# Rotary projection: fixed rows staged late, remainders on GpSimd, transposes moved behind the key products

## What was changed

- The fixed rows get another place: they are loaded into `rot[0][1]` and rounded into `parts[0][1]` (both first used by chunk 1) instead of the buffers of `p_terms`. Their load is issued after the rotary tables, and these after all rows of X. ScalarE rounds them, and VectorE takes their remainder, after chunk 0 has been split. VectorE's wait for the placed rows before the first `p_terms` goes; GpSimd waits for the rounding before it writes `rot` of chunk 1, and ScalarE for the placing before it writes `parts` of chunk 1.
- The remainder of the rotated rows (`lo_part`) goes from VectorE to GpSimd, after both combinations of a chunk.
- TensorE transposes the next chunk after the key products instead of between the query and the key products.
- ScalarE first takes a square root of a blank tile, which loads its table.
- The four semaphores of the normalisation are shared by the three blocks that use them, with offset counts.

```diff
-        fixed = terms[0][0:FIXED, 0:2, :]
-        fixed_hi = terms[0][0:FIXED, 2:4, :].bitcast(F32R)
-        fixed_lo = terms[1][0:PARITY * 2 * PAIRS, :, :].bitcast(F32R)
+        SLOPES = PARITY * 2 * PAIRS
+        fixed = rot[0][1][0:FIXED, :, :]
+        fixed_hi = parts[0][1][0:FIXED, :, :]
+        fixed_lo = parts[0][1][FIXED:FIXED + SLOPES, :, :]
...
             load_x(1)
-            sp.dma_start(fixed, consts["fixed_rows"].rearrange("r (n t) -> r n t", n=2)).then_inc(s_fixed, 16)
...
-            sp.dma_start(tables[:, :, :], consts["rotary"]).then_inc(s_const, 16)
             for g in range(2, LNG):
                 load_x(g)
+            sp.dma_start(tables[:, :, :], consts["rotary"]).then_inc(s_const, 16)
+            sp.dma_start(fixed, consts["fixed_rows"].rearrange("r (n t) -> r n t", n=2)).then_inc(s_fixed, 16)
...
+                    if c == 1:
+                        pool.wait_ge(s_rounded, 2)
                     for n, op in enumerate((ALU.subtract, ALU.add)[i:]):
                         pool.tensor_tensor(rot[i][c % 2][0:m, n, :], terms[i][0:m, 2 * n, :],
                                            terms[i][0:m, 2 * n + 1, :], op).then_inc(s_rot, 1)
+                for i in range(2):
+
+                    m = rows[i]
+                    pool.wait_ge(s_hi_part[i], c + 1)
+                    whole = rot[i][c % 2][0:m, :, :]
+                    pool.tensor_tensor(whole.bitcast(F32R), whole, parts[i][c % 2][0:m, :, :].bitcast(F32),
+                                       ALU.subtract).then_inc(s_lo_part[i], 1)
...
                 for i in range(2):
-                    if i == 1 and c + 1 < CHUNKS:
-                        turn_chunk(c + 1)
...
                     mm.then_inc(s_qk, 1)
+                if c + 1 < CHUNKS:
+                    turn_chunk(c + 1)
...
         @block.scalar
         def _(act):
-            act.wait_ge(s_fixed, 16)
-            act.copy(fixed_hi, fixed).then_inc(s_rounded, 1)
-            root(act, veps, sd, s_var, s_sd, 0)
+
+            act.wait_ge(s_blank, 1)
+            act.activation(blank[:, 1:2], blank[:, 0:1], ACT.Sqrt)
+            root(act, veps, sd, s_var, s_sd, normed, 0)
...
+                if c == 1 and i == 0:
+                    act.wait_ge(s_placed, 16 * 3 * PARITY)
                 act.copy(parts[i][c % 2][0:m, :, :], rot[i][c % 2][0:m, :, :]).then_inc(s_hi_part[i], 1)
...
             split_chunk(0)
-            root(act, veps, sd, s_var, s_sd, 1)
+            act.wait_ge(s_fixed, 16)
+            act.copy(fixed_hi, fixed).then_inc(s_rounded, 1)
+            root(act, veps, sd, s_var, s_sd, normed, 1)
...
         @block.vector
...
             normalise_group(0)
-            dve.wait_ge(s_rounded, 1)
-            dve.tensor_tensor(fixed_lo, fixed[0:PARITY * 2 * PAIRS], fixed_hi[0:PARITY * 2 * PAIRS].bitcast(F32),
-                              ALU.subtract).then_inc(s_rounded, 1)
...
             normalise_group(1)
+            dve.wait_ge(s_rounded, 1)
+            dve.tensor_tensor(fixed_lo, fixed[0:SLOPES], fixed_hi[0:SLOPES].bitcast(F32),
+                              ALU.subtract).then_inc(s_rounded, 1)
             dve.wait_ge(s_const, 16)
-            dve.wait_ge(s_placed, 16 * 3 * PARITY)
...
-                if c:
-                    lo_part(c - 1, 0)
                 if c + 1 < CHUNKS:
                     rest_chunk(c + 1)
                 if c < CHUNKS:
                     terms_of(c, 1)
-                if c:
-                    lo_part(c - 1, 1)
```

More of the change, by code:

```diff
@@ L40, with normalise @@
 LNT = TILES // LNG
-def normalise(dve, step, X, stats, mv, veps, sd, rstd, nwt, nmr, s_var, s_sd, s_nmr, g):
+def normalise(dve, step, X, stats, mv, veps, sd, rstd, nwt, nmr, s_var, s_sd, s_nmr, normed, g):
     a, b = g * LNT, (g + 1) * LNT
@@ L51, in normalise @@
     dve.tensor_scalar(veps[:, a:b], mv[:, a:b, 1], EPS, None, ALU.add).then_inc(s_var, 1)
-    dve.wait_ge(s_var, g + 1)
+    dve.wait_ge(s_var, normed + g + 1)
     step(dve.tensor_scalar(nwt[:, a:b], veps[:, a:b], -0.5, None, ALU.mult), False)
-    dve.wait_ge(s_sd, g + 1)
+    dve.wait_ge(s_sd, normed + g + 1)
     step(dve.reciprocal(rstd[:, a:b], sd[:, a:b]))
@@ L61, in normalise, with root, scale_row_tile, scale_rows @@
                              ALU.mult, ALU.mult).then_inc(s_nmr, 1)
-def root(act, veps, sd, s_var, s_sd, g):
-    act.wait_ge(s_var, g + 1)
+def root(act, veps, sd, s_var, s_sd, normed, g):
+    act.wait_ge(s_var, normed + g + 1)
     act.activation(sd[:, g * LNT:(g + 1) * LNT], veps[:, g * LNT:(g + 1) * LNT], ACT.Sqrt).then_inc(s_sd, 1)
-def scale_row_tile(act, X, rstd, nmr, xn, s_nmr, s_xn, t):
+def scale_row_tile(act, X, rstd, nmr, xn, s_nmr, s_xn, normed, t):
     if t % LNT == 0:
-        act.wait_ge(s_nmr, t // LNT + 1)
+        act.wait_ge(s_nmr, normed + t // LNT + 1)
     act.activation(xn[:, t, :], X[:, t, :], ACT.Identity, bias=nmr[:, t:t + 1],
                    scale=rstd[:, t:t + 1]).then_inc(s_xn, 1)
-def scale_rows(act, X, rstd, nmr, xn, s_nmr, s_xn, g):
+def scale_rows(act, X, rstd, nmr, xn, s_nmr, s_xn, normed, g):
     for t in range(g * LNT, (g + 1) * LNT):
-        scale_row_tile(act, X, rstd, nmr, xn, s_nmr, s_xn, t)
-def ffn(nc, X, x_dram, Wg, w1, w2, xn_dram, acc, consts, out_dram, tag):
+        scale_row_tile(act, X, rstd, nmr, xn, s_nmr, s_xn, normed, t)
+def ffn(nc, X, x_dram, Wg, w1, w2, xn_dram, acc, consts, out_dram, norm, tag):
     first = x_dram is not None
@@ L186, in ffn @@
         s_acc = sem("s_acc")
[L187 to L190, removed]
+        s_vec, s_var, s_sd, s_nmr, steps = norm
+        normed = LNG * ("a", "p", "b").index(tag)
         s_xn = sem("s_xn")
@@ L465, in copy_turned @@
                 act.copy(xt[:, t % NX, :], up[t % NX][:, 0:D]).then_inc(s_xt, 1)
-            root(act, veps, sd, s_var, s_sd, 0)
-            scale_rows(act, X, rstd, nmr, xn, s_nmr, s_xn, 0)
-            root(act, veps, sd, s_var, s_sd, 1)
+            root(act, veps, sd, s_var, s_sd, normed, 0)
+            scale_rows(act, X, rstd, nmr, xn, s_nmr, s_xn, normed, 0)
+            root(act, veps, sd, s_var, s_sd, normed, 1)
             for t in range(TILES):
@@ L474, in _ @@
                 if LNT <= ahead < TILES and t % LNT:
-                    scale_row_tile(act, X, rstd, nmr, xn, s_nmr, s_xn, ahead)
+                    scale_row_tile(act, X, rstd, nmr, xn, s_nmr, s_xn, normed, ahead)
                 if t % LNT == LNT - 1 and t + 1 < TILES:
-                    scale_row_tile(act, X, rstd, nmr, xn, s_nmr, s_xn, ahead + 1)
+                    scale_row_tile(act, X, rstd, nmr, xn, s_nmr, s_xn, normed, ahead + 1)
                     if ahead + 2 < TILES:
-                        root(act, veps, sd, s_var, s_sd, (ahead + 2) // LNT)
+                        root(act, veps, sd, s_var, s_sd, normed, (ahead + 2) // LNT)
                 if t % LNT == LNT - 1 and t // LNT - 1 in range(KD):
@@ L549, in _ @@
         def _(dve):
-            steps = [0]
             def step(ins, wait=True):
@@ L561, in _ @@
                     dve.wait_ge(s_x[g], 16)
-                normalise(dve, step, X, stats, mv, veps, sd, rstd, nwt, nmr, s_var, s_sd, s_nmr, g)
+                normalise(dve, step, X, stats, mv, veps, sd, rstd, nwt, nmr, s_var, s_sd, s_nmr, normed, g)
             def rest_w1(e, k):
@@ L713, with project @@
 LANES = (0, 64)
-def project(nc, X, x_dram, Wq, Wk, Wv, consts, held, q_dram, k_dram, qt, kt, v_all, loaded):
+def project(nc, X, x_dram, Wq, Wk, Wv, consts, held, q_dram, k_dram, qt, kt, v_all, loaded, norm):
     assert CT == LNT
@@ L743, in project @@
         tables = sb("p_tables", [P, 4, SEQ], F32)
+        blank = sb("p_blank_tile", [P, 2], F32)
         wraw = sb("p_wraw", [P, KD, NW], F32)
@@ L771, in project @@
         s_w = sem("p_w")
[L772 to L775, removed]
+        s_vec, s_var, s_sd, s_nmr, steps = norm
+        normed = LNG
         s_x = [sem(f"p_x{g}") for g in range(LNG)]
@@ L791, in project @@
         s_placed = sem("p_placed")
+        s_blank = sem("p_blank")
         s_vout = sem("p_vout")
@@ L923, in _ @@
         def _(act):
-            act.wait_ge(s_fixed, 16)
-            act.copy(fixed_hi, fixed).then_inc(s_rounded, 1)
-            root(act, veps, sd, s_var, s_sd, 0)
-            scale_rows(act, X, rstd, nmr, X, s_nmr, s_xn, 0)
+            act.wait_ge(s_blank, 1)
+            act.activation(blank[:, 1:2], blank[:, 0:1], ACT.Sqrt)
+            root(act, veps, sd, s_var, s_sd, normed, 0)
+            scale_rows(act, X, rstd, nmr, X, s_nmr, s_xn, normed, 0)
             act.wait_ge(s_w, 64)
@@ L956, in _ @@
             split_chunk(0)
-            root(act, veps, sd, s_var, s_sd, 1)
-            scale_rows(act, X, rstd, nmr, X, s_nmr, s_xn, 1)
+            act.wait_ge(s_fixed, 16)
+            act.copy(fixed_hi, fixed).then_inc(s_rounded, 1)
+            root(act, veps, sd, s_var, s_sd, normed, 1)
+            scale_rows(act, X, rstd, nmr, X, s_nmr, s_xn, normed, 1)
```

(17 more changed lines are left out.)

## What the kernel has to compute

```python
x = x + 0.5 * ffn(layernorm(x), Wg, w1, w2)           # 8 experts, top 2
x = x + attn(layernorm(x), Wq, Wk, Wv, Wo)
x = x + 0.5 * ffn(layernorm(x), Wg, w1, w2)

def attn(x, Wq, Wk, Wv, Wo):
    q, k, v = heads(x @ Wq), heads(x @ Wk), heads(x @ Wv)
    q, k = rope(q, cos, sin), rope(k, cos, sin)       # [x1*cos - x2*sin, x1*sin + x2*cos]
    scores = q @ k.T * HD ** -0.5 + slopes * minimum(pos_k - pos_q, 0)
    weights = softmax(where(pos_k > pos_q, -inf, scores))
    return concat_heads(weights @ v) @ Wo
```

## Where the time went without the edit

| what | us |
|---|---|
| median of three runs | 976.8 |
| the profiled execution | 978.71 |
| its span in the profile | 976.5 |
| first rows of `project` issued to load | 305.71 |
| first matmul of the projection itself | 323.62 |
| first rotary product (`p_terms`) | 337.82 |
| last load of group 2 issued | 389.59 |
| first work of `attend` | 392.46 |

### Profiler output for the unedited kernel

The page is one execution under the profiler, slowest core; times in us unless marked ns, Lnnn a source line. Parts: engine busy times, 40 slices in busy tenths (PEclk is TensorE's granted clock), DMA queues, the critical chain, the costliest instruction groups (busy, mean ns, idle before and its releaser), DMA issues. The chain is left out here.

```text
span 976.5 us, 18082 instructions
## 1 busy us (share of the span) xinstructions
PE 839.7 (86%) x6604; PEld 706.3 (72%) x6604; DVE 559.0 (57%) x1304; ACT 469.2 (48%) x1040; POOL 228.2 (23%) x186
## 2 busy tenths in 40 slices
PE   6379999999991583899999999987559999999994
PEld 6279999999991463555555555357549999999993
DVE  6754455444441483888898988027754654445540
ACT  6134455444441341046776777745324554444540
POOL 0135333454221042000000000000043344543323
PEclk9999999999996787569999999987569999999997
DMA  9315454455315428422221200003624434544314
GB/s 316 119 49 135 125 118 89 93 140 130 69 22 153 94 97 225 88 51 51 51 47 36 70 2 3 2 1 97 248 54 115 116 92 97 140 128 120 80 22 113
DMA packets 61177, 92.76 MB, mean 95 GB/s; under 512 B 8376, under 2 KB 49976, under 8 KB 60152
## 3 DMA queue, kind: packets, MB, share of 16 engines
q1 hardware_dynamic: 45768, 71.12, 24.1%
q0 software_dynamic: 15360, 20.98, 13.0%
HBM read 68.62 MB, written 27.53 MB: 98 GB/s over the span
## 5 line engine op out<-in xcount | busy, mean ns | idle before, releaser
L1351 ACT ACTIVATE a_probs<-a_score 128x512 f32<-128x512 f32 (+1 forms) x256 | 126.1, 578 | 59.9 <-PE a_score L1221 45.5
L1377 DVE TENSOR_REDUCE a_piecemax<-a_ring 128x1 f32<-128x512 f32 (+1 forms) x256 | 149.0, 649 | 4.6 <-PE a_ring L1233 2.5
L1233 PE MATMUL a_ring<-kt,qt 50*128 50x512 f32 (+3 forms) x384 | 127.7, 448 | 19.1 <-PEq L725 17.1
L668 DVE SCALAR_TENSOR_TENSOR hlo_a<-up_a,hhi_a 128x320 fp32r<-128x320 f32 x128 | 63.0, 492 | 75.5 <-ACT hhi_a L510 72.5
L668 DVE SCALAR_TENSOR_TENSOR hlo_b<-up_b,hhi_b 128x320 fp32r<-128x320 f32 x128 | 63.0, 492 | 75.4 <-ACT hhi_b L510 72.4
L1252 PE MATMUL a_score<-qt,kt 52*128 52x512 f32 (+1 forms) x256 | 101.1, 467 | 4.8 <-ACT a_probs L1351 3.7
L322 POOL DMA_INDIRECT accumulated<-ysb_b,row_out_b x40 | 62.8, 1570 | 129.3 <-ACT ysb_b L518 105.2
L322 POOL DMA_INDIRECT accumulated<-ysb_a,row_out_a x40 | 62.7, 1567 | 129.5 <-ACT ysb_a L518 105.3
L433 PE MATMUL down_a<-w2hi_a,hhi_a 128*128 128x256 f32 x320 | 92.2, 288 | 0.0
L433 PE MATMUL down_b<-w2hi_b,hhi_b 128*128 128x256 f32 x320 | 92.2, 288 | 0.0
L1233 PEld LDWEIGHTS a_ring<-kt,qt 50*128 50x128 f32 x384 | 70.6, 209 | 28.4 <-issue 17.4
(11 more groups left out here) (270 smaller groups left out, 2046.4 us busy)
## 6 DMA issues: line engine op xcount, KB each, us to landing
w1raw_a<-in_L_ffn_w SPq DMA_DIRECT2D x8, 1024.0 KB, 6.0
w2raw_a<-in_L_ffn_w SPq DMA_DIRECT2D x8, 1024.0 KB, 5.2
w1raw_b<-in_L_ffn_w SPq DMA_DIRECT2D x8, 1024.0 KB, 6.1
w2raw_b<-in_L_ffn_w SPq DMA_DIRECT2D x8, 1024.0 KB, 5.3
qt<-q_parts SPq DMA_DIRECT2D x16, 256.0 KB, 5.2
X<-in_L_attn_x SPq DMA_DIRECT2D x4, 512.0 KB, 6.1
normalised<-xn_a SPq DMA_DIRECT2D x4, 512.0 KB, 12.2
X<-accumulated SPq DMA_DIRECT2D x4, 512.0 KB, 9.1
```

The lines of the kernel that those rows point to most:

```text
L668: dve.scalar_tensor_tensor(hlo[:, f, a:a + HALFCAP], up[i % 4][:, 0:HALFCAP], 0.0, hhi[:, f, a:a + HALFCAP].bitcast(F32), ALU.max, ALU.sub ...
L1233: mm = pe.matmul(bank[:, at * w:(at + 1) * w], qt[lane:lane + MROWS, 2 * m + q, i * P:(i + 1) * P], kt[lane:lane + MROWS, m, k0:k0 + w], s ...
L1351: act.activation(to[:, p, par, :], score[k % SCORES][:, 0:w], ACT.Exp).then_inc(expd, 1)
L1377: dve.tensor_reduce(piecemax[:, par, p, i:i + 1, k0 // BANK], ring[use % RING][:, 0:w], AX.X, ALU.max, negate=True).then_inc(emptied, 1)
```

## Timing with the edit

The edit saved 1.0% of the run time.

The changed kernel takes 968.07 us (median of four runs, 964.53 to 968.34), the kernel before on the same chip 976.64 us: 8.6 us less, a ratio of 0.9899 (95% interval 0.9877 to 0.992). The ratio is not the quotient of the two medians, which is 0.9912; by the ratio the gain is 9.9 us. In the profiled executions the span went from 976.5 to 965.9 us. That profiled execution of before (978.71 us) lay 2 us above its kernel's median and the one of after (968.03 us) on it, so spans show 2 us more than medians do.

What follows compares the result with a forecast made beforehand. The prediction took two head waits and SyncE's queue at the tail to bound projection; through GpSimd's chunks attention would start at about 384 us instead of 392.5, 8.7 us earlier, giving 968 us, range 963 to 973.

Steps and rivals of the forecast that it cites:

- The head: Start of the projection block: fixed rows land about 323 us, rotary products start at about 326.5 us, 11.3 us earlier.
- two waits: Head of projection: ScalarE stands until the fixed rows land; VectorE idles 11.18 us until they are placed.
- the placing would then cost nothing: Placing of fixed rows: some 16 us from issue, lands near 343 us, wanted by chunk 1's rounding at about 348.
- The first products 5 us earlier: Head of projection: first products start about 5 us earlier.
- the two reasons that the prediction gave: Head of projection: neither the fixed rows nor the table load stand before the normalisation, so products start about 5 us earlier.
- GpSimd, the mis-sized term: GpSimd in projection: remainders double its combinations (3.53 and 1.68 us) to 10.4 us a chunk, without a gap from chunk 1.
- The way to a loss that the prediction named: GpSimd's remainders cost twice its combinations: 5.2 us more in each last three chunks, 984 us; chance of slower 0.05.
- Chunk 1, right by luck: GpSimd in projection: chunk 1 begins at about 344.5 us, runs without a gap and ends at 355.
- The tail: End of projection: SyncE's queue waits for chunk 1's remainders, then issues loads and stores without pause, ending at about 390.2 us.
- the 384 forecast: Attention's start: chunk 3 ends at 376, plus a store issue, group 2's loads (5.6 us) and the barrier (2.3 us).
- The transposes, a term left at zero: TensorE in projection: moving the transposes brings chunk 0's and 1's key products forward and costs nothing; no gain given.
- The 8.7 us of the forecast: Projection's whole gain: attention starts at about 384 us instead of 392.5, stated as 8.7 us earlier.

## Looking back

### Why the prediction was right, and by which errors

**The main cause of the 8.6 us.** Before, the table of fixed rows was staged in the buffers of the rotary products, so VectorE idled 11.18 us, until 337.82 us, for six transfers that place it. In buffers first used by chunk 1 nobody waits for the placing, and VectorE starts at 327.11 us. With the old staging alone put back in the changed kernel, VectorE idled 13.13 us there and the kernel took 977.02 us against 976.44 for before: no gain. With the new staging alone (remainders and transposes as before) it took 970.97 us, and with the transposes moved as well 967.45 us. With the new buffers but the old times of load and rounding, the kernel took 968.49 us, so it is the buffers that count.

**The head.** The prediction said that two waits bound it, that the fixed rows would land at about 323 us, that VectorE would start the rotary products at 326.5 us (11.3 us earlier), and that the placing would then cost nothing. ScalarE's wait for them ended at 323.68, the products started at 327.11, and ScalarE rounded chunk 1 at 350.98 us without a wait. This held. What holds the head now is the landing of the fixed rows: ScalarE idled 6.75 us for it.

**The first products 5 us earlier.** True (317.80 in place of 323.62 us), but of little worth: with new buffers and the old times of load and rounding they started at 322.91 us, and the kernel took 968.49 us, like the changed one. The early start runs into ScalarE's idle 6.75 us before the fixed rows; loading them early and rounding them late, which might save both, was not run. Of the two reasons that the prediction gave, the table load did leave the path, but the square root of the blank tile is not what moved it. With that square root left out the load still ran at 305.16 us, right at the start. Before, it ran right behind a rounding that had to wait for the fixed rows until 314.38 us:

```profile
315.44 1.28 ACT L67 ACT_TABLE_LOAD   x1
```

**GpSimd, the mis-sized term.** The prediction gave 10.4 us a chunk (the 3.53 and 1.68 us of a chunk's combinations before, doubled), no gap from chunk 1 on, chunk 3 done at 376 us, and from that attention's start at 384 us. GpSimd took 7.2 to 7.4 us a chunk (3.7 to 3.8 for the combinations and 3.6 for the remainders), still idled 4.45 us in chunk 1, and was done at 370.22 us, 3.5 us before SyncE came to issue its last remainder. One reading went wrong: the prices of before were not GpSimd's own. The same combinations took 1.25 us each in chunk 0 (3.75 us for three) and 1.7 in chunk 3 (5.08 for three), where VectorE was taking remainders:

```profile
340.39 3.75 POOL L871 TENSOR_TENSOR p_rot<-p_terms 128x512 f32<-128x512 f32 x3 [40.47 <-DVE p_terms L1017]
372.67 5.08 POOL L871 TENSOR_TENSOR p_rot<-p_terms 128x512 f32<-128x512 f32 x3 [4.58 <-DVE p_terms L1017]
```
```profile
372.50 1.22 DVE L1024 TENSOR_TENSOR p_rot<-p_rot,p_parts 128x1024 fp32r<-128x1024 f32 x1
...
374.83 1.78 DVE L1024 TENSOR_TENSOR p_rot<-p_rot,p_parts 64x512 fp32r<-64x512 f32 x1
```

That remainders cost what combinations of the same size cost was right: a 128x1024 remainder took 2.4 us, and two undisturbed combinations 2.5. The way to a loss that the prediction named, remainders at twice that price, did not come. The Trainium skill, "SBUF — State Buffer", section "Who interferes with whom", says that a VectorE instruction with both inputs in SBUF contends with a GpSimd instruction that reads SBUF, while one with at most one such input (outside its two-port modes) does not. The traces agree: combinations ran at 1.25 to 1.30 us beside the rotary products, which read one input from PSUM, and those that began while a remainder, with two inputs in SBUF, was running took 1.66 to 2.28 us. Moving the remainders to GpSimd ends that overlap, but the remainders are slower there, and with them on VectorE the kernel took 967.45 us, no worse.

**Chunk 1, right by luck.** The prediction had GpSimd work without a gap from 344.5 us and end chunk 1 at 355. It began at 343.87, and the chunk's last store was issued at 355.76, but with 7.4 us of work in place of 10.4 and 4.45 us of idleness that the prediction excluded. GpSimd waited for ScalarE's rounding, which stands behind the scaling of the last group of rows:

```profile
345.83 0.61 DVE L50 TENSOR_SCALAR p_veps<-p_mv 128x4 f32<-128x4 f32 x1
346.48 1.22 DVE L52 TENSOR_SCALAR p_nwt<-p_veps 128x4 f32<-128x4 f32 x1
```
```profile
348.60 2.08 ACT L73 ACTIVATE X<-X,p_nmr,p_rstd 128x256 f32<-128x256 f32 x4 [1.91 <-DVE p_nmr L59]
350.58 0.52 ACT L960 COPY v_all<-p_v 128x64 f32<-128x64 f32 x4
350.98 1.06 ACT L954 CAST p_parts<-p_rot 128x1024 fp32r<-128x1024 f32 x1
```

Part of that wait comes from the moved remainders themselves. They push chunk 1's combinations to 343.87 to 347.66 us, and while these ran, two VectorE instructions on 128x4 elements took 0.61 and 1.22 us. With the remainders on VectorE GpSimd stood still at that point, both took 0.17 us, and ScalarE rounded chunk 1 1.0 us earlier, counted from the first load.

**The tail.** SyncE's queue still sets it, as in the kernel before: 22.9 us from chunk 1's last store to group 2's last load, 22.6 before. Attention started at 381.52, 2.5 us before the 384 forecast, which ran through GpSimd's chunks 2 and 3. Had the prediction let the queue go on from its 355 us as before (25.5 us from chunk 1's last store to attention), it would have come to 380.5.

**The transposes, a term left at zero.** The prediction said that moving them brings the key products forward and costs nothing, and put no gain on it. With them alone put back, the kernel took 970.07 us, 2 us more (0.9 us in the profiled `project`), and VectorE idled 2.51 us for chunk 0's key products, because the transposes in front of them wait for rows that are scaled late. On top of the new staging alone they took 970.97 to 967.45 us. With the old staging in place, moving them and the remainders gained nothing in the medians: before, VectorE did not idle for chunk 0's key products, so it is the late staging that makes the wait which the transposes remove.

**The sum.** 968 us was forecast, 968.07 measured. That is closer than the terms deserve. The 8.7 us of the forecast is itself loosely added: 384 and 392.5 are 8.5 apart, and its terms unrounded give 383.6. In the profiled executions attention started 10.9 us earlier (0.6 of it because the block itself began earlier): the GpSimd term was too dear and the transposes' gain was missing. The medians show 2 us less than the spans, because the profiled execution of before was one of its slower ones. Why runs of one kernel differ by that much is not settled. The longer ones had the lower mean granted clock: with the old staging put back, 0.903 at 984.4 us and 0.915 at 973.78. In the first of these, 8 us came from a spell of low clock late in attention (0.56 over 27 us); the profiled execution of before has no such spell.

### What to carry to other kernels

When a wait for a transfer stands on the critical path, ask first whether the wait protects a buffer rather than data: the new staging alone was worth 5.5 us here, it kept its worth with the old times of load and rounding, and without it the rest brought nothing in the medians. The placing could even come late: its transfers were issued 8 us later than before (327.10 against 319.08 us). A unit price read where two engines overlap is a price of the overlap, so when the change moves the other engine's work, take it from a stretch where that engine is still. And a reordering which "costs nothing" should be asked what waits behind it: the item moved back may itself have been waiting.

### What the runs showed of the hardware

- GpSimd and VectorE hold each other up, on both sides, and the one that begins first goes first: three combinations of 512 columns took 3.72 us without and 5.08 us with VectorE's remainders beside them. A 64x512 remainder took 0.67 us when it began 0.15 us ahead of a combination (which then took 1.67 us) and 1.78 us when it began just behind one.
- Small VectorE instructions can be held up as well: two on 128x4 elements took 0.61 and 1.22 us beside GpSimd's combinations and 0.17 us with GpSimd idle.
- GpSimd's subtraction of 128x1024 into fp32r took 2.4 us, VectorE's 1.2 to 1.3 us where it hardly waited for GpSimd (1.6 to 1.8 us where it did).
- ScalarE's table load was not held by the wait of the first function that needs it: without the square root of the blank tile it ran at 305.16 us, and the first square root at 311.05.
- TensorE's granted clock was 0.50 (the lower level, 1.2 GHz) for the first 40 us of `attend` in both kernels, with TensorE busy 36.8 of them, after 17.1 us of idleness before and 18.9 us after. The longer pause had no price there, since `attend` kept its length.
